# Sums started two slots sooner, and selection copies and quarters moved, in a graph attention layer on eight cores

**Profile.** One profiled execution on the slowest core, in us unless ns is written; L12 is line 12 of the kernel. 1 busy time (PEld: TensorE's weight loads), 2 busy tenths in 40 slices (PEclk: granted clock), 3 DMA queues, 4 the chain that ended last, 5 costly groups with the idle time before them and its releaser, 6 DMA issues.

```text
span 770.2 us, 24475 instructions; the slowest of 8 cores (761.2 to 770.2 us)
## 1 busy us (share of the span) xinstructions
PE 723.5 (94%) x10763; PEld 328.0 (43%) x10763; DVE 687.0 (89%) x754; ACT 644.6 (84%) x586; POOL 604.5 (78%) x388
## 2 busy tenths in 40 slices
PE   5978797999999999999999999999999999999995
PEld 3756574333444444334443443343444333344442
DVE  3687566999999999999999989999999999999981
ACT  2355474899999999899999989999999989999980
POOL 4377971498898878899989879999989789999400
PEclk9998899999999999999999999999999999999998
DMA  7494666233443343344243344344343344334110
GB/s 170 148 283 138 188 185 211 59 119 113 129 128 108 97 129 116 100 144 129 90 129 115 88 130 131 104 126 128 118 120 100 121 131 133 105 121 130 24 39 19
DMA packets 103692, 94.27 MB, mean 122 GB/s; under 512 B 16024, under 2 KB 102808, under 8 KB 103576
## 3 DMA queue, kind: packets, MB, share of 16 engines
q1 hardware_dynamic: 102216, 91.83, 40.1%
q10 hardware_dynamic: 1360, 0.79, 0.5%
HBM read 81.03 MB, written 11.57 MB: 120 GB/s over the span
## 4 chain that ended last, share of the span: by engine, by line
DVE 66%; PE 16%; issue 8%; POOL 3%; ACT 3%; DMA 2%; DVEq 1%; ACTq 0%; POOLq 0%
DVE ps L1093 59%; PE den_bank L1374 4%; PE num_bank L1377 3%; PE v L1279 3%; DVE v L1105 3%; DMA ps<-in_L_gnn_Wr_t_dram 2%; ACT ps L818 2%; PE v L1351 2%; DVE ps L900 1%; PE v L1252 1%; PE num_bank L1279 1%; PE den_bank L1287 1%; POOL ps L628 1%; PE v L1391 1%; DVEq L1019 0%
## 5 line engine op out<-in xcount | busy, mean ns | idle before, releaser
L1093 DVE SCALAR_TENSOR_TENSOR ps<-v,tbl 128x1536 f32<-128x1536 f32 (+2 forms) x357 | 575.3, 1679 | 8.8 <-PE v L1351 7.9
L818 ACT ACTIVATE ps<-ps,shift 128x1536 f32<-128x1536 f32 (+1 forms) x352 | 533.9, 1534 | 34.9 <-DVE ps L1093 14.6
L1377 PE MATMUL num_bank<-ps,table 128*32 128x256 f32 x4096 | 257.0, 383 | 0.0
L1374 PE MATMUL den_bank<-ps,table 128*1 128x256 f32 x4096 | 252.5, 378 | 0.0
L1377 PEld LDWEIGHTS num_bank<-ps,table 128*32 128x32 f32 x4096 | 115.5, 109 | 94.7 <-issue 36.1
L1351 PE MATMUL v<-drow,sel 27*128 27x256 bf16 x2048 | 139.7, 273 | 14.4 <-ACT v L812 10.8
L615 POOL TENSOR_TENSOR tbl<-tbl,pen 128x1536 f32<-128x1536 f32 (+1 forms) x44 | 149.6, 3400 | 3.4
L612 POOL TENSOR_TENSOR tbl<-pen,raw 128x1536 f32<-128x1536 f32 (+1 forms) x43 | 145.9, 3393 | 3.4
L1374 PEld LDWEIGHTS den_bank<-ps,table 128*1 128x1 f32 x4096 | 88.6, 83 | 112.6 <-issue 36.1
L1351 PEld LDWEIGHTS v<-drow,sel 27*128 27x128 bf16 x2048 | 40.8, 92 | 165.2 <-issue 99.1
L609 POOL TENSOR_SCALAR tbl<-raw 128x1536 f32<-128x1536 f32 (+1 forms) x43 | 61.7, 1434 | 44.6 <-DVE ps L1093 42.5
(11 more groups left out here) (137 smaller groups left out, 284.8 us busy)
## 6 DMA issues: line engine op xcount, KB each, us to landing
table<-table_dram SPq DMA_DIRECT2D x128, 264.0 KB, 3.9
raw<-in_adj_dram SPq DMA_DIRECT2D x40, 768.0 KB, 5.2
ps<-in_x_dram SPq DMA_DIRECT2D x15, 512.0 KB, 7.4
table_dram<-stage SPq DMA_DIRECT2D x8, 528.0 KB, 3.6
table_dram<-table SPq DMA_DIRECT2D x8, 528.0 KB, 4.1
sel<-col_dram SPq DMA_DIRECT2D x256, 6.0 KB
raw<-in_adj_dram SPq DMA_DIRECT2D x4, 512.0 KB, 4.6
resid_dram<-ps SPq DMA_DIRECT2D x1, 1024.0 KB, 9.4
```

The costliest lines, as they stand in the source:

```text
L818: nc.scalar.activation(here, here, ACT.Exp, bias=shift[:, m:m + 1], scale=scales[m]).then_inc(p_ready, 1)
L1093: ins = v.scalar_tensor_tensor(ps[:, u % 2, m, lo:hi], V[u % 2][:, lo:hi], 0.0, tbl[:, u % TBL_RING, bass.ds(which[m], 1), lo:hi].rearrang ...
L1374: ins = mm(DEN[part][g * D:g * D + 1, :], table[:, s, j, C + m:C + m + 1], p, start=False, stop=False, skip_group_check=True)
L1377: ins = mm(NUM[part][g * D:(g + 1) * D, :], table[:, s, j, m * D:(m + 1) * D], p, start=False, stop=False, skip_group_check=True)
```

**Starting point.**

| | us |
|---|---|
| median of 3 runs | 770.41 (770.23 to 772.1) |
| the profiled execution | 772.03 |
| span of its slowest core | 770.2 |
| TensorE matmul busy | 723.5 (94%) |
| VectorE busy | 687.0 (89%) |
| ScalarE busy | 644.6 (84%) |
| GpSimd busy | 604.5 (78%) |

**Task.**

```python
def _L0_gnn_ref(x, adj_matrix, W, We, be, a_src, a_dst, Wr, br):
    h = (x @ W.T).reshape(n, H, D)
    s_src = jnp.einsum('nhd,hd->nh', h, a_src)
    s_dst = jnp.einsum('nhd,hd->nh', h, a_dst)
    attn = s_src[:, None, :] + s_dst[None, :, :]
    attn = attn + adj_matrix[:, :, None] * We[:, 0] + be
    mask = (adj_matrix > 0)[:, :, None]
    attn = jnp.where(mask, attn, -jnp.inf)
    attn = jax.nn.leaky_relu(attn, ALPHA)
    attn = jax.nn.softmax(attn, axis=1)
    h_out = jnp.einsum('ijh,jhd->ihd', attn, h).reshape(n, H * D)
    return h_out + x @ Wr.T + br

h = jnp.maximum(_layernorm(x, axis=-1), 0.0)
x = x + _L0_gnn_ref(h, adj, ...)
```

**Patch.**

`CHUNK_AT` goes from (11, 10) to (9, 8), so the sums of a part begin two slots sooner after its rows, and what hangs on it moves along. A part's first chunk waits for the exponential of its fourth head. That head's slot lies 6 after the unit's first row (14 for the second part), so the distance falls from 5 to 3 slots for even units and from 4 to 2 for odd ones. In the projection stage, six copies that fill `sel` move from every third tile from 12 on to every second from 1 on; transpose, copy and split of a quarter come four tiles later and its store one block of four tiles later; and the loads of x from the fourth on wait until the projection's weights are there.

```diff
@@ -56,10 +56,10 @@
 ROOTS = [(0, 2), (2, 4), (4, 8)] + [(t, t + 8) for t in range(8, T, 8)]
 TABLE_STEPS = {13: (0, 0), 15: (0, 1), 18: (0, 2), 20: (0, 3), 23: (1, 0), 26: (1, 1), 28: (1, 2), 31: (1, 3),
                35: (2, 0), 39: (2, 1), 41: (2, 2), 44: (2, 3)}
-SEL_AT = 12
+SEL_AT = 1
 WARM = 4
 STEP = 5
-CHUNK_AT = (11, 10)
+CHUNK_AT = (9, 8)
 
 
 def slot(u, m):
@@ -418,6 +418,7 @@
             load_x(1)
             load_x(2)
             sp.dma_start(br_all[:, :], br.partition_broadcast(P)).then_inc(br_here, 16)
+            sp.wait_ge(wall_here, 16)
             load_x(3)
             load_x(4)
             sp.dma_start(be_all[:, :], be.partition_broadcast(P)).then_inc(be_here, 16)
@@ -487,7 +488,7 @@
                                  adj_t[first:first + size_of(2) * P, 0:IB].rearrange("(n p) i -> p n i", p=P))\
                       .then_inc(third_here, 16)
                 for g in range(NQ - 1):
-                    if b == (g + 1) * QT // BT + 2:
+                    if b == (g + 1) * QT // BT + 3:
                         store_quarter(g)
                 first = b - QT // BT - 4
                 if first == 0:
@@ -685,7 +686,7 @@
                 for g in range(NQ - 1):
                     if t == (g + 1) * QT:
                         quarter(g)
-                    if t == (g + 1) * QT + 5:
+                    if t == (g + 1) * QT + 9:
                         split(g)
                 if t in TABLE_STEPS:
                     tables(*TABLE_STEPS[t])
@@ -1013,14 +1014,14 @@
                 for s in range(ahead, stats_until(t)):
                     aggregate(s)
                 ahead = stats_until(t)
-                if t >= SEL_AT and (t - SEL_AT) % 3 == 0 and (t - SEL_AT) // 3 < 2 * SEL_RING:
-                    fill_sel(*divmod((t - SEL_AT) // 3, 2))
+                if t >= SEL_AT and (t - SEL_AT) % 2 == 0 and (t - SEL_AT) // 2 < 2 * SEL_RING:
+                    fill_sel(*divmod((t - SEL_AT) // 2, 2))
                 if t >= 0 and t % 3 == 2 and len(which) < H:
                     which.append(v.value_load(w_neg[0:1, len(which):len(which) + 1], min_val=0, max_val=1))
                 for g in range(NQ - 1):
                     if t == g * QT + QT + 1:
                         quarter_ends(g, g * QT, (g + 1) * QT)
-                    if t == g * QT + QT + 4:
+                    if t == g * QT + QT + 8:
                         keep_quarter(g)
                 if t == T - 2:
                     quarter_ends(NQ - 1, T - QT, T - 4)
@@ -1303,7 +1304,7 @@
                     flip_x(t + 1)
                 project(t)
                 for g in range(NQ - 1):
-                    if t == g * QT + QT + 6:
+                    if t == g * QT + QT + 10:
                         turn_quarter(g)
 
             def keep_warm(n):
```

**Outcome.** New time over old: 1.0284, so slower.

The changed kernel takes 793.26 us (791.19 to 793.42), against 770.35 us before: a ratio of 1.0284, with a 95% interval of 1.0265 to 1.0304. It is slower by 22.9 us. Two of the kernels further down had one or both dies of the chip at a lower clock in half or more of their executions, and their numbers come from executions or cores without that.

The account below looks back on a forecast made before the run. VectorE was taken to set the pace while the units run, with TensorE almost as full. 770.4 + 14 (waits in the units) - 2.7 (end) - 5 (projection) = 776.7 us; predicted 777, range 763 to 789.

Parts of the forecast that it names:

- The direction and the cause: Slower by over 0.3%, chance 0.62, as VectorE waits on the first chunk of an odd unit's second part.
- The place and the length of the wait: Odd unit's second part: first chunk starts 2.75 us after the score; VectorE waits about 0.6 us in every 16 slots.
- what the slots behind lose: Slots after that wait: some lose up to 0.4 us more, as TensorE's 1.73 us is longer than VectorE's 1.68.
- The end: After the last score: two slots of chunks leave the end, 2.7 us less.
- The projection stage: VectorE's 11.2 us of waits for quarters' transposes should go with four tiles' delay; about 5 us reaches the end.

**Why the prediction was wrong.**

The direction and the cause were right, the size was not: 777 us was predicted with a range of 763 to 789, and 793.26 us was measured, 22.9 us slower instead of 6.7.

**The main cause.** With the sums two slots closer, the first chunk of an odd unit's second part reaches TensorE before ScalarE has written the start values (1.03 us) and taken the exponential (1.58 us). TensorE stands idle 1.10 us there in every 16 slots, all its later work waits in the fixed order behind it, and 16 slots take 29.56 us instead of 28.2. With only this start of the sums changed the kernel took 801.28 us against 770.75. With the whole change but the sums one slot closer instead of two it took 762.27 us, and the numerators had no idle time before them. With all of TensorE's work left in its new place, but the numerators of the odd units reading a fixed tile (so that they are left out in effect and nothing waits for the exponentials there), it took 762.63 us, in one execution. So it is the wait, and neither the new places nor the order.

**The place and the length of the wait: about right.** The prediction put the chunk's start 2.75 us after the last score's end. In the trace the score ends at about 237.7 us (ScalarE takes over at 237.88 after 0.15 us) and the chunk starts at 240.46. It put VectorE's wait behind it at 0.6 us; 0.43 us was measured.

**The step that failed: what the slots behind lose.** It was priced at up to 0.4 us in every 16 slots. With the wait of 0.6 us that makes up to 1.0 us, and over 22 groups of 16 slots up to 22 us, not the 20 that the prediction has; and of its 13 to 20 it then took 14, near the low end. Nine scores in a row started 1.77 us apart instead of 1.66, which is some 0.9 us. VectorE's own pace is 1.66 us (the prediction had the mean duration, 1.68), and TensorE's slot is 1.745 us, the mean of 1.76 with numerators and 1.73 with denominators; only the shorter one had been read. Nine times that difference is some 0.8 us, and the rest is the second wait below. 0.43 + 0.9 gives 1.33 us, and the 16 slots are 1.34 us longer (29.56 - 28.22). The prediction had said itself that TensorE has little to make up a stall with; its sum left out most of what follows from that.

Over 22 groups 1.33 us would be 29.5 us, and the units took 27.3 to 31.9 us longer, each core compared with itself. That the two agree so well is partly luck: groups around the shorter units lose less than 1.3 us, and a lower clock adds some us on most cores (both below). That the slots behind lose their time to TensorE's pace is read from the trace and this sum; a kernel with 41 us of TensorE's products left out was to isolate it and did not, as its clock fell too and it took 808.53 us.

**A second wait, not priced.** An odd unit's first part is just as close to its fourth head's exponential. In the changed kernel it is mostly hidden, since TensorE runs late by then: the chunk starts 0.49 us after its row (254.59 - 254.10) where 0.32 is usual, so some 0.17 of the 0.9 us is this wait. With the second part's wait alone taken away it came out (0.33 us on TensorE, 0.31 on VectorE), and the units took 628.0 to 629.8 us; with both taken away they took 617.6 to 622.4 us on four cores with a clock of 0.986 to 0.992, close to the 619.6 to 622.2 us of before.

**The short units and the clock, not priced.** Every 11 units a unit of four tiles stands among those of six. Behind three of the four of them the waits of the changed kernel are longer, 1.42 us for the start values and then 1.10 us for the exponential, with one row between, on every core. At the first of these places the granted clock fell on all eight cores, at the second on four and at the third on four, each time from 1.00 (2.4 GHz) to 0.50 (1.2 GHz) for some us. These are the windows of the slowest core at the second place, with the clock as the third number from the right:

```profile
326.00:328.00 2.00, 0.58 (x14) 0.12 (x6) 1.89 (x3) 1.85 (x3) 1.68 (x6) 1.00 0.02 4
328.00:330.00 2.00, 0.90 (x14) 0.40 (x12) 2.00 (x2) 2.00 (x2) 1.92 (x3) 0.59 0.12 32
330.00:332.00 2.00, 2.00 (x20) 0.60 (x12) 0.78 (x1) 1.93 (x2) 1.92 (x2) 0.50 0.40 125
```

Two chunks took 2.79 and 2.77 us there instead of 1.50. The core with the shortest span has the same two waits there, but its clock stayed at 1.00, and its chunk took 1.50 us:

```profile
326.65 0.39 PE L1352 MATMUL v<-drow,sel 27*128 27x256 bf16 x6 [1.42 <-ACT v L813]
328.14 1.50 PE L1378 MATMUL num_bank<-ps,table 128*32 128x256 f32 x24 [1.10 <-ACT ps L819]
```

So the idle time alone does not settle whether the clock falls; what else does is open. The three groups of 16 slots in which the slowest core's clock fell took 31.3, 32.3 and 31.1 us instead of 29.6, some 6 us together; the core with the shortest span has only the first of them. Its units took 648.2 us and those of the slowest core 652.9. In the kernel before, the clock of its slowest core is 1.00 in all stretches read from 180 to 740 us. The Trainium skill, "TensorE: Matmul & The Clock Gate", Part 1, describes a gate with a half and a full rate that follows how busy the engine has been; the two levels in these windows, 0.50 and 1.00, agree.

**The end: right.** 2.7 us less was predicted. From the last score to the end it takes 19.0 us instead of 21.6.

**The projection stage: the size about right, the reason incomplete.** 5 us was predicted. With the projection stage's moves alone the kernel took 764.05 us against 770.75, so 6.7 us. VectorE's waits for the quarters' transposes fell from 11.2 us to 5.5 on the slowest cores, as hoped in part. What was not priced at all is the new wait ahead of the fourth load of x, after which the weights land sooner. Over the eight cores the second projection's weights landed 9.5 to 16.3 us after their issue before and 8.3 to 10.6 after, and its products began at 13.31 to 19.15 us before and at 12.05 to 14.45 after. How much of the 6.7 us each of the moves brings was not tried by itself.

**How the cause is read from the trace.** The Trainium skill, "Perfetto Trace Analysis", Optimization Strategy, advises to find the gaps on the engine that one optimises for, and to ask which semaphore ends them. Here that question had to be asked twice: VectorE's gaps name TensorE's row, and only TensorE's own gap of 1.10 us names ScalarE.

**What to carry to other kernels.**

When a consumer is moved closer to its producer, list for each place the slowest chain that feeds it, with what that engine does in between (here start values before the exponential), since one slot can be free and the next cost 30 us. Where two engines are nearly full, a stall of the one costs the other what reaches it at once (here 0.43 of 1.10 us) plus the difference of their paces (here 1.745 against 1.66 us) times the slots until the next slack, so read the pace of both kinds of slot and not of one. Time lost in short waits can hide in busy time, so compare start to start.

**What the runs showed of the hardware.**

Less work made the kernel slower. With 41 us of TensorE's products left out it took 808.53 us against 793.26: in nearly every group of 16 slots the granted clock fell from 1.00 to 0.50 for some 3 us, after idle stretches of 1.42 and 1.10 us close together; its mean over a span was 0.944 to 0.951. In the changed kernel itself such a pair of stretches stands at three places on each of the eight cores, and the clock fell at 16 of these 24 and stayed at 1.00 at the other 8. Stalls of 1.10 us alone, in a TensorE that was otherwise full, left it at 1.00 over the 110 us from 180 to 290.
